# A transformer block in fp32 on one core: the weighted values of each attention step in two halves, with a score tile and a tile for the maxima between them

## The chip, the cores and the metric

The kernel runs on one core of a Trainium2 chip. Its time is the device time of one execution in microseconds; the number given is the median of several runs. TensorE (PE in the profile) does the matmuls, with its weight loads shown apart as PEld; VectorE is DVE, ScalarE is ACT, GpSimd is POOL and SyncE is SP.

## The reference

One transformer block with conditioning, 2 sequences of 1024 tokens, width 256, 16 heads of 16, MLP width 1024, all in fp32:

```python
xn = _modulate(_layernorm(x, ln1_w, ln1_b), shift_a, scale_a)
q = (xn @ wq + bq).reshape(B, S, H, hd).transpose(0, 2, 1, 3)      # k, v alike
scores = jnp.einsum('bhqd,bhkd->bhqk', q, k) / math.sqrt(hd)
attn = jax.nn.softmax(scores, axis=-1)
out = jnp.einsum('bhqk,bhkd->bhqd', attn, v)
x = residual + (out.transpose(0, 2, 1, 3).reshape(B, S, D) @ wo + bo)
xn = _modulate(_layernorm(x, ln2_w, ln2_b), shift_f, scale_f)
x = residual + (gelu(xn @ w1 + b1) @ w2 + b2)
```

The shifts and scales come from the conditioning vector. Each row of the scores has its exact maximum subtracted before the exponential.

## The kernel before, in words

The program is written engine by engine; the order of the instructions on each engine is the order of the text, and semaphores tie the engines together. It has three parts: the projections with the first maxima (to about 108 us of the profile), the attention steps (to about 496 us), and the MLP.

The attention works on 8 groups of four heads (`NG`, `HG`). A group has 16 steps (`STEPS`): two halves of 512 queries, and in each half eight chunks of 128 keys. So there are 128 steps. In a step, for each of the four heads j:

- TensorE computes a score tile, 128 keys by 512 queries (`scores_for_exp`, line 507), from bf16 parts stacked over 98 rows. Score tiles use two PSUM banks in turn, so a tile waits for the exponential of the tile two before it (`probs_ready`, line 504). From step 12 of group 6 on (`LAST_MAX_STEP`) there are four banks.
- ScalarE takes the exponential into `probs` (line 852), and counts `probs_ready`.
- TensorE multiplies with the values (line 682): the stationary operand is `v_group`, 128 keys by 32 columns, fp32, and the result goes to the 32 partitions of PSUM that belong to head j. The four heads so lie beside each other in four column strips of the array, and all write bank `PV_BANK`, accumulated over the eight chunks. Each fp32 matmul shows up as two instructions. The last one of a step counts `pv_step`.

Score tiles run one step ahead. The order on TensorE in one step is: tile for the maxima (0, first half), score tile 0 of the next step, maxima tile (0, second half), score tile 1, wait for all four exponentials of this step (line 676), weighted values, score tile 2, maxima (1, first), score tile 3, maxima (1, second). The tiles for the maxima (line 480) are scores with queries in the partitions, 128 by 1024 in two matmuls, for a head of the next group. VectorE reduces each pair to a row maximum (`tile_max`, line 1007) and counts `smax_read`; the pair of banks is free for TensorE after that. They exist for all steps up to step 11 of group 6. At steps 0, 4, 8 and 12 TensorE also turns the eight maxima of a head (`turn_max`, line 494), ScalarE copies them (line 818) and SyncE stores them into the stack.

At the end of a half (steps 7 and 15) ScalarE waits for `pv_step` after its exponential of tile 1 and copies the accumulated sums from `PV_BANK` to `out_t` (lines 881 to 884). TensorE waits for the copy (`out_t_ready`, line 706) and transposes it in four pieces (line 708), and VectorE divides by the row sums (lines 1116 and 1120). GpSimd refills `v_group` after `pv_step` (line 434).

In group 7 TensorE has more work at the end of some steps (`c_early`, and hidden chunks of the MLP): transposes of the attention's output (A, steps 0 and 1), output projection (O, line 591, steps 2 to 5), transposes for the MLP (T, steps 9 to 12), hidden chunks in steps 13 and 14. At step 7 ScalarE computes a square root, with two table loads (line 858).

Of the kernel before, what the change touches and what calls it, by code (L numbers as in the profile page):

```python
# [41 lines left out]
def layer_program(nc, x, cond, ln1_w, ln1_b, ln2_w, ln2_b, wq, bq, wk, bk, wv, bv, wo, bo,  # L42
# [8 lines left out]
    TB = S // P  # L51
    HG = 4
# [14 lines left out]
    with ExitStack() as ctx:  # L67
        def sb(name, shape, dt):
            return ctx.enter_context(nc.sbuf_tensor(name, shape, dt))

        def sem(name):
            return ctx.enter_context(nc.semaphore(name))
# [4 lines left out]
        v_group = sb("v_group", [P, TB, HG, 32], F32)  # L77
# [66 lines left out]
        probs = work[:, :].rearrange("p (a j q) -> p a j q", a=2, j=HG)  # L144
# [3 lines left out]
        psum = ctx.enter_context(nc.psum_tensor("psum", [P, 8, 512], F32))  # L148
        ST_BANK, PV_BANK, MISC_BANK = 4, 6, 7
# [25 lines left out]
        pv_step = sem("pv_step")  # L175
# [103 lines left out]
        def slot_of(group):  # L279

            return (group % SLOTS) * (HG * 2 * S)
# [171 lines left out]
        def _(pe):  # L453
# [22 lines left out]
            def scores_for_max(tile, slot, j, qc, half):  # L476

                if half == 0 and tile >= 2:
                    pe.wait_ge(smax_read, tile - 1)
                last = nc.tensor.matmul(  # L480
                    psum[:, 2 * (qc % 2) + half, :],
                    stack_flat[0:KS, head_in_stack(slot, j, 0, qc * P, P)],
                    stack_flat[0:KS, head_in_stack(slot, j, 1, half * 512, 512)],
                    start=True, stop=True)
                if half == 1:
                    last.then_inc(smax_psum, 1)

            def turn_max(head, j):

                if head:  # L490

                    pe.wait_ge(neg_t_ready, head)
                pe.wait_ge(neg_ready, head + 1)
                nc.tensor.transpose(psum[0:16, MISC_BANK, 0:64].bitcast(BF16),  # L494
                                    neg_max[:, j % 2, :, :].rearrange("p a t -> p (a t)"),
                                    ident_bf[:, :]).then_inc(misc_psum, 1)

            def scores_for_exp(slot, step, j, tile):

                half, kc = divmod(step, TB)  # L500
                same = [u for u in range(max(tile - HG, 0), tile) if st_bank(u) == st_bank(tile)]
                if same:

                    pe.wait_ge(probs_ready, same[-1] + 1)
                elif tile > HG:
                    pe.wait_ge(smax_read, NG * HG * TB)
                last = nc.tensor.matmul(  # L507
                    psum[:, st_bank(tile), :],
                    stack_flat[0:KS + 2, head_in_stack(slot, j, 1, kc * P, P)],
                    stack_flat[0:KS + 2, head_in_stack(slot, j, 0, half * 512, 512)],  # L510
                    start=True, stop=True)
                last.then_inc(st_psum, 1)
                return last
# [13 lines left out]
            for i, (kind, b, tg, c) in enumerate(a_jobs):  # L527
# [9 lines left out]
                if kind == "T":  # L537
                    pe.wait_ge(xhat_ready, 4 * tg + 4)
                    for t in range(4):
                        last = nc.tensor.transpose(psum[:, bank, t * P:(t + 1) * P],  # L540
                                                   xhat[:, 4 * tg + t, c * P:(c + 1) * P], ident[:, :])
# [3 lines left out]
                if kind in "QK":  # L545
                    pe.wait_ge(wqk_in, 32)
                    w = wq_sb if kind == "Q" else wk_sb
                    for k in range(DC):
                        last = nc.tensor.matmul(psum[:, bank, :], w[:, k, c * P:(c + 1) * P],  # L549
                                                xn_t[:, k, tg * 512:(tg + 1) * 512],  # L550
                                                start=(k == 0), stop=(k == DC - 1))
                else:
                    pe.wait_ge(wv_in, 16)
                    for t in range(2):
                        token = (4 * tg + 2 * c + t) * P
                        for k in range(DC):
                            last = nc.tensor.matmul(psum[:, bank, t * D:(t + 1) * D],  # L557
                                                    xn_t[:, k, token:token + P], wv_sb[:, k, :],
                                                    start=(k == 0), stop=(k == DC - 1))
# [86 lines left out]
            def group_steps(group):  # L646


                more = group + 1 < NG
                slot, next_slot = slot_of(group), slot_of(group + 1)  # L650
                for step in range(STEPS):
                    ahead = (group + 1) * HG + 1 + step // 4
                    ahead_group, ahead_j = divmod(ahead, HG)
                    qc = (2 * step) % TB
                    last_of_group = step + 1 == STEPS

                    def next_scores(j):
                        if last_of_group and not more:
                            return
                        if last_of_group:  # L660
                            pe.wait_ge(max_row_in[j], 32 * (group + 2))
                        scores_for_exp(next_slot if last_of_group else slot, (step + 1) % STEPS, j,
                                       (group * STEPS + step + 1) * HG + j)

                    def max_scores(tile, half):
                        if ahead < NG * HG:
                            scores_for_max(ahead * TB + qc + tile, slot_of(ahead_group), ahead_j, qc + tile, half)

                    if step % 4 == 0 and ahead < NG * HG:
                        pe.wait_ge(stack_in[ahead_j], 16 * NTERM * (ahead_group + 1))  # L670
                    max_scores(0, 0)
                    next_scores(0)
                    max_scores(0, 1)
                    next_scores(1)

                    pe.wait_ge(probs_ready, (group * STEPS + step + 1) * HG)
                    if step == 0 or step == 4:
                        pe.wait_ge(v_group_ready, group * 2 + 1 + step // 4)
                    if step % TB == 0 and (group or step):
                        pe.wait_ge(out_t_ready, group * 2 + step // TB)  # L680
                    for j in range(HG):
                        last = nc.tensor.matmul(psum[32 * j:32 * j + 32, PV_BANK, :],  # L682
                                                v_group[:, step % TB, j, :], probs[:, step % 2, j, :],
                                                start=(step % TB == 0), stop=(step % TB == TB - 1))
                    last.then_inc(pv_step, 1)
                    next_scores(2)
                    max_scores(1, 0)
                    next_scores(3)
                    max_scores(1, 1)
                    if step % 4 == 0 and more:  # L690
                        if step % TB == 0 and (group or step):

                            pe.wait_ge(attn_ready, group * 2 + step // TB)
                        turn_max((group + 1) * HG + step // 4, step // 4)
                    if step % TB == TB - 1:

                        half = step // TB
                        if more:
                            pe.wait_ge(neg_t_ready, (group + 1) * HG + 2 * half + 2)
                        else:  # L700
                            pe.wait_ge(attn_ready, group * 2 + half)
                        if last_of_group and not more:

                            pe.wait_ge(probs_ready, NG * STEPS * HG)
                            hidden_chunk(0, 2)
                        pe.wait_ge(out_t_ready, group * 2 + half + 1)
                        for t in range(4):
                            last = nc.tensor.transpose(psum[:, MISC_BANK, t * P:(t + 1) * P],  # L708
                                                       out_t[:, t * P:(t + 1) * P], ident[:, :])
                        last.then_inc(misc_psum, 1)  # L710
                    if more:
                        continue
                    if step == 0:

                        pe.wait_ge(smax_read, NG * HG * TB)
                        pe.wait_ge(attn_ready, NG)
                        pe.wait_ge(late_in, 16 * 4)
                    for job in c_early.get(step, ()):
                        if job in A_OF_GROUP_6:
                            pe.wait_ge(attn_ready, 2 * (NG - 1))  # L720
                        c_job(*job)
                    if step in HIDDEN_STEPS:

                        pe.wait_ge(xn2_ready, DC * 2)
                        pe.wait_ge(w_split, 2)
                        pe.wait_ge(*c_read("T", 1, HIDDEN_STEPS[step]))
                        hidden_chunk(0, HIDDEN_STEPS[step])
# [451 lines left out]
```

## Time and profile before

| | |
|---|---|
| median of 3 runs | 600.1 us (599.95 to 600.34) |
| span of the profiled execution | 600.4 us |
| TensorE busy | 559.7 us (93%), 2882 matmuls |
| VectorE busy | 430.4 us (72%) |
| ScalarE busy | 365.2 us (61%) |
| GpSimd busy | 80.0 us (13%) |

In a row of the timeline stand the start and the length in us, the engine, the line, the operation, what it writes and reads, the shapes, how many instructions are merged into the row, and in square brackets the idle time of the engine before it with what ended it. Matmuls are pipelined and their ends are modelled, so intervals between starts say more than busy times do.

### The profile page before, as it was taken

How to read it: one execution, taken by the hardware profiler on the slowest of the kernel's cores; microseconds unless marked ns; L12 is line 12 of the kernel's file. 1: busy time of each engine (PE TensorE's matmuls, PEld its weight loads, DVE VectorE, ACT ScalarE, POOL GpSimd, SP SyncE). 2: the span in 40 equal slices, each digit the busy share in tenths (PEclk: the TensorE clock that was granted, in tenths of full speed). 3: DMA queues.
4: the chain of work that ended last, by engine and by line, in shares of the span. 5: the costliest groups of instructions: out<-in, count | busy, mean ns of one | idle time of the engine just before them, and what ended most of it. 6: DMA issues, size and time to landing. Idle time of an engine off the chain costs nothing.

```text
span 600.4 us, 8067 instructions
## 1 busy us (share of the span) xinstructions
PE 559.7 (93%) x2882; PEld 241.6 (40%) x2882; DVE 430.4 (72%) x582; ACT 365.2 (61%) x684; POOL 80.0 (13%) x73
## 2 busy tenths in 40 slices
PE   2688888899999999999999999999989899999996
PEld 2345335232222222222222222222225337788885
DVE  6677889788888888888888888888823456861461
ACT  1251535677777777777777777777786874442240
POOL 9141258400000000100000000040031000000000
PEclk9997989999999999999999999999999999999999
DMA  8516111221122112121131122100000000010111
GB/s 269 177 29 103 27 27 29 36 44 28 29 39 41 28 27 39 29 41 28 30 53 28 28 36 46 28 0 2 2 0 2 1 1 1 1 35 0 35 35 35
DMA packets 21848, 22.00 MB, mean 37 GB/s; under 512 B 8594, under 2 KB 14900, under 8 KB 21812
## 3 DMA queue, kind: packets, MB, share of 16 engines
q1 hardware_dynamic: 20476, 19.95, 17.1%
q10 hardware_dynamic: 1336, 1.58, 0.8%
q8 instruction: 21, 0.34, 0.2%
q14 instruction: 15, 0.12, 0.1%
HBM read 6.70 MB, written 2.10 MB: 15 GB/s over the span
## 4 chain that ended last, share of the span: by engine, by line
PE 84%; DVE 9%; ACT 4%; issue 1%; DMA 0%; POOL 0%; DVEq 0%; SPq 0%; ACTq 0%
PE psum L682 21%; PE psum L507 20%; PE psum L480 18%; PE psum L604 15%; DVE row_max L1007 4%; PE psum L549 3%; DVE attn_sb L953 3%; PE psum L591 2%; ACT work L852 2%; PE psum L557 2%; PE psum L708 1%; PE psum L494 1%; DVE neg_max L1013 1%; DVE neg_max L1016 1%; PE psum L642 1%
## 5 line engine op out<-in xcount | busy, mean ns | idle before, releaser
L1007 DVE TENSOR_REDUCE row_max<-psum 128x1 f32<-128x1024 f32 x256 | 302.3, 1219 | 64.1 <-PE psum L480 62.6
L852 ACT ACTIVATE work<-psum 128x512 f32<-128x512 f32 x512 | 276.9, 596 | 92.0 <-PE psum L507 87.2
L507 PE MATMUL psum<-stack 98*128 98x512 bf16 x512 | 189.3, 383 | 1.4 <-ACT v_all L807 1.0
L480 PE MATMUL psum<-stack 96*128 96x512 bf16 x512 | 176.8, 383 | 11.1 <-DVE row_max L1007 7.8
L682 PE MATMUL psum<-work,v_group 128*32 128x512 f32 x1024 | 136.4, 605 | 3.1 <-ACT work L852 2.8
L507 PEld LDWEIGHTS psum<-stack 98*128 98x128 bf16 x512 | 47.9, 97 | 175.2 <-ACT work L852 141.9
L480 PEld LDWEIGHTS psum<-stack 96*128 96x128 bf16 x512 | 49.0, 98 | 54.4 <-DVE row_max L1007 16.3
L416 POOL TENSOR_TENSOR v_group<-v_all,bv_wide 128x272 f32 (+1 forms) x16 | 12.1, 760 | 316.8 <-PE psum L682 316.8
L682 PEld LDWEIGHTS psum<-work,v_group 128*32 128x32 f32 x1024 | 20.1, 108 | 44.8 <-issue 35.1
L1139 DVE CAST hid_high<-hid_full 128x512 fp32r<-128x512 f32 x32 | 13.5, 422 | 32.8 <-ACT hid_full L906 32.4
L906 ACT ACTIVATE hid_full<-psum,cols 128x512 f32<-128x512 f32 x32 | 21.5, 690 | 18.8 <-PE psum L604 18.8
L604 PE MATMUL psum<-xn_high,w_high 128*128 (+1 forms) x64 | 26.1, 408 | 0.0
L915 ACT ACTIVATE mlp_out_t<-psum,cols 128x512 f32<-128x512 f32 x8 | 5.5, 689 | 32.4 <-PE psum L604 32.4
L604 PE MATMUL psum<-hid_high,w_high 128*128 128x512 f32 x64 | 25.0, 391 | 0.0
L604 PE MATMUL psum<-xn_high,w_low 128*128 (+1 forms) x64 | 25.0, 390 | 0.0
L604 PE MATMUL psum<-xn_low,w_high 128*128 (+1 forms) x64 | 25.0, 390 | 0.0
L604 PE MATMUL psum<-hid_high,w_low 128*128 128x512 f32 x64 | 24.9, 389 | 0.0
L604 PE MATMUL psum<-hid_low,w_high 128*128 128x512 f32 x64 | 24.9, 389 | 0.0
L1141 DVE TENSOR_TENSOR hid_low<-hid_full,hid_high 128x512 fp32r<-128x512 f32 x32 | 22.2, 692 | 1.1
L389 POOL TENSOR_TENSOR parts<-rest,parts 128x512 bf16<-128x512 f32 x16 | 18.5, 1160 | 21.0 <-ACT parts L796 21.0
L549 PE MATMUL psum<-work,wq_sb 128*128 128x512 f32 x32 | 17.0, 658 | 3.7 <-ACT work L774 1.9
L549 PE MATMUL psum<-work,wk_sb 128*128 128x512 f32 x32 | 17.9, 690 | 0.0
(89 smaller groups left out, 433.5 us busy)
## 6 DMA issues: line engine op xcount, KB each, us to landing
stack<-parts SPq DMA_DIRECT2D x192, 64.0 KB, 2.4
w_sb<-in_L_cond_w SPq DMA_DIRECT2D x2, 1024.0 KB, 9.6
out_dram<-x_sb SPq DMA_DIRECT2D x8, 256.0 KB, 2.2
x_sb<-in_x ACTq DMA_DIRECT2D x2, 512.0 KB, 5.9
x_sb<-in_x SPq DMA_DIRECT2D x2, 512.0 KB, 7.4
stack<-neg_max_t SPq DMA_DIRECT2D x64, 2.0 KB
wt_sb<-in_L_cond_wt_attn ACTq DMA_DIRECT2D x1, 512.0 KB, 6.3
wt_sb<-in_L_cond_wt_ffn SPq DMA_DIRECT2D x1, 512.0 KB, 8.7
```

The source lines that it names most:

```text
L389: nc.gpsimd.tensor_tensor(parts[:, side + 2, token_slice(b, c, tg)], rest[:, i % 2, :], parts[:, side + 1, token_slice(b, c, tg)], ALU.sub ...
L480: last = nc.tensor.matmul(psum[:, 2 * (qc % 2) + half, :], stack_flat[0:KS, head_in_stack(slot, j, 0, qc * P, P)], stack_flat[0:KS, head_i ...
L507: last = nc.tensor.matmul(psum[:, st_bank(tile), :], stack_flat[0:KS + 2, head_in_stack(slot, j, 1, kc * P, P)], stack_flat[0:KS + 2, head ...
L549: last = nc.tensor.matmul(psum[:, bank, :], w[:, k, c * P:(c + 1) * P], xn_t[:, k, tg * 512:(tg + 1) * 512], start=(k == 0), stop=(k == DC ...
L604: mm = nc.tensor.matmul(out, w[a], x[b], start=first and i == 0, stop=last and i == 2)
L682: last = nc.tensor.matmul(psum[32 * j:32 * j + 32, PV_BANK, :], v_group[:, step % TB, j, :], probs[:, step % 2, j, :], start=(step % TB == ...
L852: nc.scalar.activation(probs[:, tile // HG % 2, tile % HG, :], psum[:, st_bank(tile), :], ACT.Exp, scale=SCALE).then_inc(probs_ready, 1)
L906: nc.scalar.activation(hid_full[:, f % HID_RING, :], psum[:, f % 4, :], ACT.Gelu, bias=cols[:, B1 + f:B1 + f + 1]).then_inc(hid_full_ready, 1)
L953: nc.vector.tensor_scalar(xhat[:, t, :], x_sb[:, t, :], mean_var[:, t, 0:1], rstd[:, t:t + 1], ALU.subtract, ALU.mult).then_inc(xhat_ready, 1)
L1007: nc.vector.reduce_max(row_max[:, j % 2, qc:qc + 1], psum[:, at:at + 2, :].rearrange("p a q -> p (a q)"), AX_X).then_inc(smax_read, 1)
L1139: nc.vector.tensor_copy(hid_high[:, f, :], hid_full[:, f % HID_RING, :]).then_inc(hid_high_ready, 1)
L1141: nc.vector.tensor_tensor(hid_low[:, f, :], hid_full[:, f % HID_RING, :], hid_high[:, f, :], ALU.subtract).then_inc(hid_ready, 1)
```

## The change

The matmuls of line 682 are cut along the queries. The first four (each again two instructions) do queries 0 to 255; then come score tile 2 and the first matmul of the second tile for the maxima; then four matmuls do queries 256 to 511, and the last of these counts `pv_step`. Score tile 3 and the rest follow as before. The start of an accumulation is marked at the first half of the bank only. Nothing changes on the other engines.

```diff
@@ -678,13 +678,18 @@
                         pe.wait_ge(v_group_ready, group * 2 + 1 + step // 4)
                     if step % TB == 0 and (group or step):
                         pe.wait_ge(out_t_ready, group * 2 + step // TB)
-                    for j in range(HG):
-                        last = nc.tensor.matmul(psum[32 * j:32 * j + 32, PV_BANK, :],
-                                                v_group[:, step % TB, j, :], probs[:, step % 2, j, :],
-                                                start=(step % TB == 0), stop=(step % TB == TB - 1))
-                    last.then_inc(pv_step, 1)
+                    def weighted_values(queries):
+                        for j in range(HG):
+                            last = nc.tensor.matmul(psum[32 * j:32 * j + 32, PV_BANK, queries],
+                                                    v_group[:, step % TB, j, :], probs[:, step % 2, j, queries],
+                                                    start=(step % TB == 0 and queries.start == 0),
+                                                    stop=(step % TB == TB - 1), skip_group_check=True)
+                        return last
+
+                    weighted_values(slice(0, 256))
                     next_scores(2)
                     max_scores(1, 0)
+                    weighted_values(slice(256, 512)).then_inc(pv_step, 1)
                     next_scores(3)
                     max_scores(1, 1)
                     if step % 4 == 0 and more:
```

## Rows read from the trace of the kernel before

**Rows 1.** The page: span, TensorE's busy time, one of the costliest groups.
```profile
span 600.4 us, 8067 instructions
PE 559.7 (93%) x2882; PEld 241.6 (40%) x2882; DVE 430.4 (72%) x582; ACT 365.2 (61%) x684; POOL 80.0 (13%) x73
...
L852 ACT ACTIVATE work<-psum 128x512 f32<-128x512 f32 x512 | 276.9, 596 | 92.0 <-PE psum L507 87.2
```
**Rows 2.** The chain that ended last, its shares by line.
```profile
by line: PE psum L682 20.8%; PE psum L507 19.8%; PE psum L480 18.1%; PE psum L604 14.6%; DVE row_max L1007 3.5%; PE psum L549 3.2%; DVE attn_sb L953 2.6%; PE psum L591 2.3%; ACT work L852 2.2%; PE psum L557 2.0%; issue 1.1%; PE psum L708 1.
```
**Rows 3.** Busy us: stretch, length, PE, PEld, DVE, ACT, POOL, clock, DMA share, GB/s.
```profile
255.90:304.00 48.10, 48.02 (x270) 13.76 (x269) 40.05 (x44) 36.17 (x71) 1.52 (x2) 1.00 0.21 34
```
**Rows 4.** The timeline, steps 14 and 15 of group 6, without maxima.
```profile
441.66 1.07 PE L682 MATMUL psum<-work,v_group 128*32 128x512 f32 x8 [0.53 <-ACT work L852]
...
444.23 1.06 PE L682 MATMUL psum<-work,v_group 128*32 128x512 f32 x8 [0.53 <-ACT work L852]
...
445.36 0.58 ACT L884 COPY rest<-psum 128x512 f32<-128x512 f32 x1 [0.20 <-PE psum L682]
...
446.09 0.63 PE L708 MATMUL psum<-ident,rest 128*128 128x128 f32 x4 [0.26 <-ACT rest L884]
```
**Rows 5.** The timeline, one plain step of group 4.
```profile
286.98 0.10 PEld L507 LDWEIGHTS psum<-stack 98*128 98x128 bf16 x1 [0.84 <-ACT work L852]
286.99 0.39 PE L507 MATMUL psum<-stack 98*128 98x512 bf16 x1
...
287.21 0.38 PE L480 MATMUL psum<-stack 96*128 96x512 bf16 x1
...
287.41 2.23 ACT L852 ACTIVATE work<-psum 128x512 f32<-128x512 f32 x4 [0.65 <-PE psum L507]
...
288.07 2.36 DVE L1007 TENSOR_REDUCE row_max<-psum 128x1 f32<-128x1024 f32 x2 [0.53 <-PE psum L480]
...
288.30 0.38 PE L480 MATMUL psum<-stack 96*128 96x512 bf16 x1
...
288.55 0.39 PE L507 MATMUL psum<-stack 98*128 98x512 bf16 x1
288.87 0.16 PEld L682 LDWEIGHTS psum<-work,v_group 128*32 128x32 f32 x8 [0.23 <-issue]
288.87 1.06 PE L682 MATMUL psum<-work,v_group 128*32 128x512 f32 x8
```
**Rows 6.** The timeline of TensorE in two short windows: the first and second wave.
```profile
285.99 0.64 PE L682 MATMUL psum<-work,v_group 128*32 128x512 f32 x4
...
286.44 0.61 PE L682 MATMUL psum<-work,v_group 128*32 128x512 f32 x4
```
**Rows 7.** The timeline, step 4 of group 7, with a job of the output projection.
```profile
460.11 1.08 ACT L852 ACTIVATE work<-psum 128x512 f32<-128x512 f32 x2 [1.14 <-PE psum L507]
...
461.60 1.68 PE L591 MATMUL psum<-wo_sb,attn_t 128*128 128x256 f32 x7
```
**Rows 8.** TensorE's timeline: where the weighted values of four steps of a group start.
```profile
267.73 1.06 PE L682 MATMUL psum<-work,v_group 128*32 128x512 f32 x8
...
270.83 1.07 PE L682 MATMUL psum<-work,v_group 128*32 128x512 f32 x8
...
279.89 1.06 PE L682 MATMUL psum<-work,v_group 128*32 128x512 f32 x8
...
283.10 1.07 PE L682 MATMUL psum<-work,v_group 128*32 128x512 f32 x8
```
**Rows 9.** The timeline, the end of a half of group 4 and the step after.
```profile
300.70 1.07 PE L682 MATMUL psum<-work,v_group 128*32 128x512 f32 x8
...
301.84 0.58 ACT L884 COPY rest<-psum 128x512 f32<-128x512 f32 x1 [0.37 <-PE psum L682]
...
302.58 0.61 PE L708 MATMUL psum<-ident,rest 128*128 128x128 f32 x4
...
306.23 0.10 PEld L480 LDWEIGHTS psum<-stack 96*128 96x128 bf16 x1 [0.18 <-DVE row_max L1007]
```

## The prediction

> **What bounds the kernel now.** I read the page first, then the chain, then the table by stretches, then the timeline of single steps. The span is 600.4 us and TensorE is busy for 559.7 us of it [rows 1]. The chain that ended last is TensorE work for the most part: the three lines of the attention steps, 682, 507 and 480, carry 20.8%, 19.8% and 18.1% of it [rows 2]. In the stretch of one whole group of 16 steps (48.1 us) TensorE is busy for 48.02 us while VectorE has 40.05 and ScalarE 36.17, at a granted clock of 1.00, which is the 2.4 GHz level [rows 3]. So in the steps that also compute maxima, TensorE sets the pace and the other two have room. There are 108 such steps: six whole groups, and steps 0 to 11 of group 6 (`ahead < NG * HG`). The other 20 steps compute no maxima. There a step is 2.56 us, and TensorE stands idle for 0.53 us of it until ScalarE's exponentials are done [rows 4].
>
> **One plain step, taken apart.** From one start of the weighted values to the next it is 288.87 - 285.99 = 2.88 us [rows 5, 6]. The eight matmuls of line 682 (four heads in four column strips, each fp32 matmul as two instructions) take 286.99 - 285.99 = 1.00 us [rows 5, 6] up to the start of the next score tile. They run in two waves of four: the second starts at 286.44, 0.45 us after the first, and four of one wave start within 0.02 us, the first wave being busy for 0.64 us where one such matmul is 0.62 at most [rows 6]. A full-array matmul of 512 columns follows the one before at 0.22 us (286.99 to 287.21 [rows 5]); the fp32 matmuls of 256 columns in line 591 also have a start every (1.68 - 0.38) / 6 = 0.217 us [rows 7]. A wave of 512 columns is therefore 0.43 us, and one of 256 columns 0.22.
> What is left over is the price of going between the two kinds of work. Into the strips: 288.55 to 288.87 is 0.32 us, against 0.22 between two score tiles, so 0.10 more. Out of them: 286.44 to 286.99 is 0.55 = 0.02 + 0.43 + 0.10. The weight load of the next score tile starts at 286.98, at the same time as its matmul, after 0.84 us without any load [rows 5]: it was not pulled under the matmuls in the strips. One visit to the strips costs 0.20 us beyond its columns.
> The last term is a wait: 288.30 to 288.55 is 0.25 us and not 0.22 [rows 5]. ScalarE's fourth exponential had only just freed the bank; ScalarE ran all four as one piece of 2.23 us from 287.41, after 0.65 us of idle time.
>
> **The change, part by part.**
> 1. Columns. The same 512 queries are streamed in both versions: 0 us. The instructions of line 682 double, from 8 to 16 per step; four of them start within 0.02 us, so two more waves' stagger is 0.04 us.
> 2. A second visit to the strips: +0.10 in and +0.10 out, 0.20 us per step. It lies on TensorE's own path, beside nothing. From its first matmul to the next tile, half a visit is 0.02 + 0.22 + 0.02 + 0.22 + 0.10 = 0.58 us.
> 3. The eight extra weight loads. Today eight loads together are 0.16 us [rows 5], and the second wave's are under the first wave of 0.43 us. A first wave of 0.22 us still covers them. Cost 0; if it did not, at most 0.16 - 0.02 = 0.14 us twice a step.
> 4. The order of ready tiles. Score tile 2 of the next step comes 0.42 us earlier (after half a visit), tile 3 comes 0.26 us later (1.70 us after the first weighted value, where it is 1.00 + 2 x 0.22 = 1.44 now). The fourth exponential now ends 0.42 + 0.60 = 1.02 us after the start of tile 3 (the first number is 286.99 to 287.41 [rows 5], the second the mean of one exponential [rows 1]), and the score tile that reuses its bank comes 5 x 0.22 = 1.10 us after tile 3. The wait of 0.03 us goes. What is late next is nothing: 0.08 us is left.
> Sum for a plain step: +0.04 + 0.20 - 0.03 = +0.21; over 108 steps +23.
> 5. VectorE's waits. One step in eight has a row of waits for the maxima: 283.10 - 279.89 = 3.21 us after a half's end where the same step without the wait is 270.83 - 267.73 = 3.10 [rows 8], and the load at 306.23 waited for VectorE [rows 9]. TensorE's own path between the two points grows by 0.24, so the 0.11 us are covered. 14 of these, with smaller ones of the same kind, give back 2 us. The tile of maxima between the halves is computed 0.42 us earlier, and here the room is smaller: VectorE's two reductions from 288.07 take 2.36 us [rows 5], so the first ends at 289.25, and the tile that overwrites its banks would start at 288.87 + 0.58 + 0.22 = 289.67. No wait, with 0.4 us left.
> 6. The copy of the sums (line 884, ScalarE), at the end of each half of a group. It waits for `pv_step`, which now comes from the second half's last matmul. Today it starts 301.84 - 300.70 = 1.14 us after the first weighted value and takes 0.58; TensorE's four transposes start at 302.58, 0.16 us after it ends, without waiting [rows 9]. After the change the second half starts at 0.58 + 0.22 + 0.32 = 1.12 us, and its two waves are 0.22 us each and not 0.43, so the copy starts at 1.12 + 1.14 - 2 x 0.21 = 1.84 and ends at 2.42. The transposes could start after tile 3 and the last tile for the maxima, at 1.12 + 0.58 + 2 x 0.22 = 2.14, but a transpose that has waited for this copy starts 446.09 - (445.36 + 0.58) = 0.15 us after it [rows 4]: 2.57. So a new wait of 0.43 us, with four transposes, the following step's score tiles and through them its weighted values queued behind it on TensorE. It replaces a wait that wasn't there. 13 such steps give +5.6, and the one at the end of group 6, in the steps without maxima, +0.45.
> 7. The 20 steps without maxima. Their cycle is fourth exponential, weighted values, score tile, two exponentials. Split, the third exponential can start after the first half, and the fourth after the second: 0.58 + 0.32 + 0.58 + 0.42 + 0.60 + 0.05 = 2.55 us (the 0.05 a guess at the release, from the 0.03 to 0.15 us of the rows above) against 2.56. Nothing gained or lost, except where a piece of the MLP or projection work stands in the step and TensorE is the bound again. The O jobs do that, where ScalarE idles 1.14 us of a step [rows 7], and I take the A jobs, transposes of about half the length, with them. Six of them at +0.21 give 1.3; the four with T jobs and the two with a hidden chunk pass the cycle by about 0.1 each: 0.7.
> Sum: 23 (part 2 and 4: 108 x 0.21 = 22.7) - 2 + 6 + 2 = +29. In 27 of the 108 steps the turned maxima stand ahead of score tile 1 and give the exponential its time already; I take it that they have no wait of 0.03 us to lose: 27 x 0.03 = 0.8, and the sum is +29.8. The profiled execution is 600.4 us; it would be 630.2. The median of the runs is 0.3 below it: **630.0 us**.
>
> **A rule weighed.** The rows have 0.10 us each way between full-array work and the strips, and no weight load ahead in either direction [rows 5]. The Trainium skill, "TensorE: Matmul & The Clock Gate", section "Architectural detail", says that TensorE's queue can pull weight loads ahead of matmuls in flight; by that a second visit would be free, and the sum would lose 108 x 0.20 us. "TensorEngine Tiling (Array Packing)", section "Key Properties", says that a change of tiling mode, not of tile alone, drains the engine; by that each visit is paid twice. This case's trace sides with the second.
>
> **The rivals.**
> A. The second visit is free, or nearly. Then a plain step loses only its 0.03 us wait, 108 times, and the 2 us of VectorE waits: 600.1 - 5.3 = 594.8 us if the copy of part 6 is also covered. That needs the added cost under about 0.03 us per step. Against it: 0.10 us in and 0.10 out stand in every step of the trace. Chance 3%. With the copy's wait kept it is 594.8 + 6 = 600.8, no change: 3%.
> B. The split visits cost what I say, but the copy doesn't hold up TensorE, because the transposes' wait is absorbed in waits that would follow anyway (score tile 0 for the third exponential). 630.0 - 6 = 624: 20%.
> C. The forecast, 626 to 634: 52%.
> D. Weight loads show. A wave of 0.22 us is too short for four loads behind it and for the next four. Between 0.05 and 0.14 us more per step: 128 x 0.05 to 128 x 0.10 is 6 to 13 us, so 636 to 643. For it: eight loads in 0.16 us leave only 0.06 us. Against: they start before the second wave needs them. 12%.
> E. ScalarE becomes the bound: the 0.08 us of part 4 are too little, and score tile 1 of each step waits for the late fourth exponential. At 0.05 us beyond the slack this is 108 x 0.05 = 5 us: 635. 7%.
> F. The change isn't what it says: the two halves are issued next to each other, so that no second visit takes place, and only 0.04 us of stagger is added, 128 x 0.04 = 5, so 605: 3%.
> The range leaves out A, F and the upper part of D: **620 to 638 us**. Faster by over 0.2% (about what a measurement here can tell from no change) has 3%, within it 3%, slower 94%.
>
> **What would show it.** In the profile after: eight matmuls of line 682's counterpart in 0.58 us up to the following score tile, twice per step; a plain step of 3.09 to 3.10 us; gaps of 0.32 us into both halves; the steps at a half's end near 3.97 us with the transposes released by ScalarE's copy; no wait for the fourth exponential at score tile 1; the steps without maxima still at 2.55. I am wrong if the second entry costs under 0.05 us, if a half visit takes over 0.65 us (weights), or if TensorE shows waits for `probs_ready` in the steps with maxima.

## The result and the profile after

The changed kernel takes 630.66 us (median of 5 runs, 630.04 to 633.55), the kernel before 600.14 us in the same series. The ratio is 1.0509, with a 95% interval of 1.0485 to 1.0532: 30.5 us slower. The forecast was 630.0: a loss of 29.8 us by its sum of parts, and of 29.9 between the medians.

The page of the changed kernel, with the lines that answer to [rows 1]. Line 682 is now 683, and the exponentials of line 852 stand at 857.

```profile
span 631.8 us, 10115 instructions
PE 590.7 (94%) x3906; PEld 259.2 (41%) x3906; DVE 431.5 (68%) x582; ACT 377.4 (60%) x684; POOL 80.0 (13%) x73
```

TensorE shows 31 us more of busy time, although it streams the same columns. The 1024 instructions more are the same work cut smaller, and the modelled ends of the matmuls cover gaps between them, so "busy" is no measure of work here. VectorE and ScalarE do the same instructions as before, in more time. (ScalarE's busy time rises by 12 us, though one exponential still takes 596 ns on average: the exponentials overlap less, so the same ones cover more time.) The table by stretches says where the time lies (first the kernel before, then the changed one, each from the first weighted values to the last; the columns are as in [rows 3]):

```profile
110.80:495.40 384.60, 377.95 (x2133) 115.13 (x2132) 294.10 (x350) 287.92 (x554) 24.96 (x21) 1.00 0.16 25
```
```profile
110.80:527.00 416.20, 409.15 (x3157) 132.65 (x3156) 295.56 (x350) 300.08 (x554) 24.91 (x21) 1.00 0.15 24
```

The attention steps take 416.2 us where they took 384.6; ahead of them lie 110.8 us in both, behind them 600.4 - 495.4 = 105.0 and 631.8 - 527.0 = 104.8 us. So the steps hold 31.6 us more, and with 0.2 us less behind them the profiled execution is 31.4 us longer. The profiled execution of the changed kernel is the longest of its five: in each of them the time is 1.8 us above the span, so the span of 631.8 belongs to the run of 633.55 us. Next, one plain step of the changed kernel, from TensorE's timeline, against [rows 5]:

```profile
274.68 0.64 PE L683 MATMUL psum<-work,v_group 128*32 128x256 f32 x8
275.25 0.39 PE L507 MATMUL psum<-stack 98*128 98x512 bf16 x1
275.48 0.38 PE L480 MATMUL psum<-stack 96*128 96x512 bf16 x1
275.79 0.64 PE L683 MATMUL psum<-work,v_group 128*32 128x256 f32 x8
276.36 0.39 PE L507 MATMUL psum<-stack 98*128 98x512 bf16 x1
...
277.24 0.38 PE L480 MATMUL psum<-stack 96*128 96x512 bf16 x1
277.46 0.38 PE L507 MATMUL psum<-stack 98*128 98x512 bf16 x1
277.77 0.42 PE L683 MATMUL psum<-work,v_group 128*32 128x256 f32 x4
```

(The view ends inside the last row, so it shows four of its eight matmuls.) The step is 277.77 - 274.68 = 3.09 us. Each half visit is 0.57 us up to the next tile (274.68 to 275.25, 275.79 to 276.36), each way in is 0.31 (275.48 to 275.79, 277.46 to 277.77). The wait for the fourth exponential is gone: 277.24 to 277.46 is 0.22, where [rows 5] had 0.25.

Then the end of a half, against [rows 9]:

```profile
290.38 0.64 PE L683 MATMUL psum<-work,v_group 128*32 128x256 f32 x8
...
292.20 0.59 ACT L889 COPY rest<-psum 128x512 f32<-128x512 f32 x1 [1.00 <-PE psum L683]
292.29 0.38 PE L480 MATMUL psum<-stack 96*128 96x512 bf16 x1
...
292.93 0.63 PE L713 MATMUL psum<-ident,rest 128*128 128x128 f32 x4 [0.26 <-ACT rest L889]
...
294.36 0.64 PE L683 MATMUL psum<-work,v_group 128*32 128x256 f32 x8
```

The copy starts 1.82 us after the first weighted value (forecast 1.84), the transposes 2.55 us after it (2.57), and are released by it. They stand 292.93 - 292.29 = 0.64 us behind the tile before them, of which 0.22 is that tile: a wait of 0.42 us. The step is 294.36 - 290.38 = 3.98 us, where it was 3.30 us in the trace of before: the next weighted values after those of 300.70 [rows 9] start at 304.00.

### The profile page after: what moved, and what is told of

Same layout as the page of the kernel before. It is cut to its first block, busy times and chain, and to the rows that moved or that the text cites. A ratio compares the mean times of both kernels' runs of the same rounds, so it can differ in the third digit from the quotient of the medians.

```text
span 631.8 us, 10115 instructions
## 1 busy us (share of the span) xinstructions
PE 590.7 (94%) x3906; PEld 259.2 (41%) x3906; DVE 431.5 (68%) x582; ACT 377.4 (60%) x684; POOL 80.0 (13%) x73
## 4 chain that ended last, share of the span: by engine, by line
PE 85%; DVE 9%; ACT 3%; issue 1%; DMA 0%; POOL 0%; DVEq 0%; SPq 0%; ACTq 0%
PE psum L683 23%; PE psum L507 21%; PE psum L480 17%; PE psum L604 14%; DVE row_max L1012 3%; PE psum L549 3%; DVE attn_sb L958 2%; PE psum L591 2%; PE psum L557 2%; PE psum L713 2%; ACT rest L889 1%; ACT work L857 1%; DVE neg_max L1018 1%; PE psum L494 1%; PE psum L583 1%
## 5 line engine op out<-in xcount | busy, mean ns | idle before, releaser
L857 ACT ACTIVATE work<-psum 128x512 f32<-128x512 f32 x512 | 289.2, 596 | 101.8 <-PE psum L507 91.6
L507 PE MATMUL psum<-stack 98*128 98x512 bf16 x512 | 193.6, 385 | 1.6 <-ACT v_all L812 1.0
L683 PE MATMUL psum<-work,v_group 128*32 128x256 f32 x2048 | 163.4, 391 | 1.0 <-ACT work L857 1.0
L683 PEld LDWEIGHTS psum<-work,v_group 128*32 128x32 f32 x2048 | 40.4, 108 | 93.8 <-issue 88.0
L889 ACT COPY rest<-psum 128x512 f32<-128x512 f32 x16 | 9.3, 584 | 15.9 <-PE psum L683 15.9
```

The costliest lines, as they stand in the source:

```text
L507: last = nc.tensor.matmul(psum[:, st_bank(tile), :], stack_flat[0:KS + 2, head_in_stack(slot, j, 1, kc * P, P)], stack_flat[0:KS + 2, head ...
L683: last = nc.tensor.matmul(psum[32 * j:32 * j + 32, PV_BANK, queries], v_group[:, step % TB, j, :], probs[:, step % 2, j, queries], start=( ...
L857: nc.scalar.activation(probs[:, tile // HG % 2, tile % HG, :], psum[:, st_bank(tile), :], ACT.Exp, scale=SCALE).then_inc(probs_ready, 1)
L889: nc.scalar.copy(out_t, psum[:, PV_BANK, :]).then_inc(out_t_ready, 1)
```

## The experiments

Each kernel is an edit of the changed kernel or of the kernel before, as named.

**The halves behind one another** (changed kernel).

```diff
                     weighted_values(slice(0, 256))
+                    weighted_values(slice(256, 512)).then_inc(pv_step, 1)
                     next_scores(2)
                     max_scores(1, 0)
-                    weighted_values(slice(256, 512)).then_inc(pv_step, 1)
```

> The split alone: both halves of 256 queries are issued one behind the other, and then score tile 2, the maxima, score tile 3 as before. The theory (a second visit to the column strips costs 0.20 us, the split itself only the stagger of eight more instructions, 0.04 us): a plain step of 2.92 to 2.93 us, 600.1 + 128 x 0.04 = 605 us. The rival, that smaller matmuls or twice as many instructions cost the time: 625 to 631 us, with the eight pairs spread over more than 1.2 us.

Measured: 600.92 us, ratio to the kernel before 1.0008 (0.9999 to 1.0018). Its timeline:

```profile
288.26 1.07 PE L683 MATMUL psum<-work,v_group 128*32 128x256 f32 x16
...
289.26 0.39 PE L507 MATMUL psum<-stack 98*128 98x512 bf16 x1
```

Sixteen instructions in four waves take 1.00 us up to the next tile, what eight in two waves took. So neither the split nor the instructions cost anything that can be measured, and even my 0.04 us of stagger was too much: four of the 605 us are missing. The stagger (four starts of a wave, 7 ns apart) is paid once per visit, between its first wave and its second. The long visit of the kernel with one visit in two steps, below, shows it: its four waves start at 303.52, 303.98, 304.40 and 304.83, which is 454, 429 and 429 ns apart, and 429 is what a wave's columns take.

**The halves behind one another only in steps 7 and 15** (changed kernel).

```diff
                     weighted_values(slice(0, 256))
+                    if step % TB == TB - 1:
+                        weighted_values(slice(256, 512)).then_inc(pv_step, 1)
                     next_scores(2)
                     max_scores(1, 0)
-                    weighted_values(slice(256, 512)).then_inc(pv_step, 1)
+                    if step % TB != TB - 1:
+                        weighted_values(slice(256, 512)).then_inc(pv_step, 1)
```

> The changed kernel, but in the steps that end a half (7 and 15) the two halves stay together, ahead of score tile 2. The theory (there the second visit costs 0.20 us and the late copy holds the transposes up for another 0.4): these steps fall from 3.98 to about 3.34 us, 13 x 0.64 + 0.45 = 9 us less, of which VectorE's waits in the step behind may take back 1.4: 622 to 623 us. The rival, that the copy's wait would be absorbed anyway: only the visits go, 14 x 0.2 = 3 us, 628 us.

Measured: 622.54 us, ratio 1.0362 (1.0339 to 1.0384). That is 8.1 us less than the changed kernel by the medians and 8.8 by the ratios. In its timeline a half's end:

```profile
286.22 1.07 PE L683 MATMUL psum<-work,v_group 128*32 128x256 f32 x16
...
288.10 0.61 PE L716 MATMUL psum<-ident,rest 128*128 128x128 f32 x4
...
289.52 0.64 PE L683 MATMUL psum<-work,v_group 128*32 128x256 f32 x8
```

The transposes start 1.88 us after the first weighted value without a wait, as they did before the change (300.70 to 302.58 [rows 9]), and the step is 3.30 us again and not 3.98. The second visits alone would be 16 x 0.2 = 3 us; the other 5 to 6 are 14 late copies that TensorE no longer waits for, at 0.42 us each. The copy's wait (part 6 of the prediction) is shown, and its size: rival B is out.

**The weighted values on the full array, whole** (kernel before) **and split** (changed kernel).

```diff
-                    for j in range(HG):
-                        last = nc.tensor.matmul(psum[32 * j:32 * j + 32, PV_BANK, :],
-                                                v_group[:, step % TB, j, :], probs[:, step % 2, j, :],
-                                                start=(step % TB == 0), stop=(step % TB == TB - 1))
+                    last = nc.tensor.matmul(psum[:, PV_BANK, :],
+                                            v_group[:, step % TB, :, :].rearrange("p j w -> p (j w)"),
+                                            probs[:, step % 2, 0, :],
+                                            start=(step % TB == 0), stop=(step % TB == TB - 1))
```

> The kernel before, with the weighted values as one full-array matmul of 512 queries in place of the four in column strips: the values of all four heads are weighted with the first head's probabilities, so three heads' probabilities go unused. The columns that TensorE streams stay the same (2 x 0.43 us). The theory (0.10 us in and 0.10 us out belong to the change between full array and strips): both gaps go, score tile 1 to the weighted values 0.22 us and not 0.32, the visit 0.87 us and not 1.00, a plain step 2.64 us, in all 570 to 578 us, with VectorE's waits a little longer. The rival, that the gaps come from going between bf16 and fp32 or from the wait for the exponentials: both gaps stay, 595 to 600 us.

> The changed kernel, with the weighted values of each half as one full-array matmul of 256 queries (same part left out as in the kernel of full-array matmuls without the split: three heads' probabilities). The theory: with no change of tiling the second visit is free, so a plain step is within 0.03 us of the unsplit full-array kernel's, and only the late copy at the half's ends is left, 14 x 0.1 to 0.4 us: 0 to 6 us above the unsplit one. The rival, that any second interleaving costs 0.2 us: 25 us or more above it.

Measured: whole 577.82 us, ratio 0.9616 (0.9597 to 0.9634); split 581.66 us, ratio 0.9700 (0.9672 to 0.9728). The timeline of the whole one, a plain step:

```profile
262.10 0.39 PE L507 MATMUL psum<-stack 98*128 98x512 bf16 x1
262.10 0.42 PEld L681 LDWEIGHTS psum<-work,v_group 128*128 128x128 f32 x2
262.33 1.02 PE L681 MATMUL psum<-work,v_group 128*128 128x512 f32 x2
262.76 0.10 PEld L507 LDWEIGHTS psum<-stack 98*128 98x128 bf16 x1 [0.24 <-ACT work L852]
263.19 0.38 PE L507 MATMUL psum<-stack 98*128 98x512 bf16 x1
...
264.97 1.02 PE L681 MATMUL psum<-work,v_group 128*128 128x512 f32 x2
```

The weighted values start 0.23 us after the score tile (0.32 in the strips), the next tile 0.86 us after that (1.00), and both weight loads are pulled ahead: that of line 681 starts with the tile before it, that of line 507 at 262.76, 0.43 us before its matmul. The step is 2.64 us, as expected. It is still fp32 between bf16, so that change of type isn't what costs the 0.10 us on each side, and the number of instructions isn't either, as the halves behind one another showed. The 0.10 us belong to going between the full array and the strips. And the split one, in a step that ends a half:

```profile
266.86 0.59 PE L682 MATMUL psum<-work,v_group 128*128 128x256 f32 x2
267.33 0.39 PE L507 MATMUL psum<-stack 98*128 98x512 bf16 x1
...
267.78 0.59 PE L682 MATMUL psum<-work,v_group 128*128 128x256 f32 x2
268.21 0.38 PE L507 MATMUL psum<-stack 98*128 98x512 bf16 x1
...
269.14 0.63 PE L712 MATMUL psum<-ident,rest 128*128 128x128 f32 x4 [0.33 <-ACT rest L888]
```

A half is 0.47 and 0.43 us, together 0.90 against 0.86. The same reordering that costs 30.5 us in strips costs 3.8 us here by the medians (5.0 by the ratios). Most of that is the late copy: from one start of the weighted values to the next, the steps at a half's end take 0.50 us more than in the unsplit kernel, and the steps behind them give 0.2 of it back. A plain step takes 2.67 us where it took 2.65, on average: 0.02 us more, against 0.20 in the strips.

**The cut at 128 queries** (changed kernel, `slice(0, 128)` and `slice(128, 512)`).

> The changed kernel with the cut at 128 queries and not at 256: the first visit streams 128, the second 384. The theory (the price is one more visit, whatever the columns in it): as the changed kernel, 630.7 us, a plain step of 3.09. The rival, that weight loads show behind a short wave (a wave of 128 columns is 0.11 us, and the loads of two waves are 0.16 us): 0.03 to 0.05 us more in each step, 635 to 637 us.

Measured: 635.46 us, ratio 1.0563 (1.0540 to 1.0585), against 1.0509 for the cut at 256: 0.5%, some 3 us more. Its timeline:

```profile
287.60 1.68 ACT L857 ACTIVATE work<-psum 128x512 f32<-128x512 f32 x3
...
287.87 0.43 PE L683 MATMUL psum<-work,v_group 128*32 128x128 f32 x8
288.25 0.10 PEld L507 LDWEIGHTS psum<-stack 98*128 98x128 bf16 x1 [0.22 <-ACT work L857]
...
288.79 0.85 PE L683 MATMUL psum<-work,v_group 128*32 128x384 f32 x8
289.57 0.10 PEld L507 LDWEIGHTS psum<-stack 98*128 98x128 bf16 x1 [0.62 <-ACT work L857]
...
501.60 0.43 PE L683 MATMUL psum<-work,v_group 128*32 128x128 f32 x8 [0.26 <-ACT work L857]
501.96 0.39 PE L507 MATMUL psum<-stack 98*128 98x512 bf16 x1
```

The first visit is 0.38 us, the second 0.78, together 1.16 us; with 256 and 256 they were 0.57 + 0.57 = 1.14 us. The price does not follow the columns. The 0.02 to 0.03 us more, in each step with maxima, are the 3 us.

The time came out where the rival of the weight loads had put it, but by luck: its cause isn't the one at work. Against a visit of 256 columns (0.57 us) each of its two waves streams 128 columns less, 0.107 us, so it should take 0.36 us, and it does take 0.36 wherever no exponential is awaited: in the steps without maxima, where four banks hold scores (501.60 to 501.96), with the same eight loads. In the steps with maxima score tile 2 needs the bank that the exponential started at 287.60 empties. That one takes 0.60 us, ends at 288.20, and the tile's load starts at 288.25, released by ScalarE. Score tile 2 now comes so early that it waits 0.02 to 0.03 us for ScalarE.

**Three visits** (changed kernel).

```diff
-                    weighted_values(slice(0, 256))
+                    weighted_values(slice(0, 128))
                     next_scores(2)
+                    weighted_values(slice(128, 256))
                     max_scores(1, 0)
```

> The dose doubled: three visits of 128, 128 and 256 queries, with score tile 2 behind the first and the maxima behind the second. The theory: the third visit costs as much as the second, 0.23 us, so a plain step of 3.32 to 3.33 us and 108 x 0.23 = 25 us, with the other steps 28 to 30 us over the changed kernel: 658 to 661 us. If weight loads show behind waves of 128 columns, 0.03 to 0.05 us more for each of the two: up to 671 us. If the price of the second visit was mostly a disturbed order of the tiles, the third costs another amount.

Measured: 662.16 us (2 runs), ratio 1.1016 (1.0987 to 1.1046). The third visit adds 0.0507 x 601.2 = 30.5 us, the second had added 0.0509 x 600.1 = 30.5. That these two are equal is chance: the second's have some 6 us of waits for the copy in them and a saved wait of 0.03 us per step, the third's the wait for the exponential that the cut at 128 showed. Step by step they can be compared. A plain step is 3.36 us here and 3.11 with the cut at 128, which has the same first visit: 0.25 us for the third. The second had cost 0.21 net and 0.24 without the saved wait. In the timeline the first visit, the way out with it, is 0.38 us again (300.06 to 300.44), with a load released by ScalarE behind it. The second, of 128 columns too, has no exponential to wait for behind it, and is 0.35 to 0.36 us:

```profile
300.06 0.42 PE L683 MATMUL psum<-work,v_group 128*32 128x128 f32 x8
300.44 0.10 PEld L507 LDWEIGHTS psum<-stack 98*128 98x128 bf16 x1 [0.22 <-ACT work L858]
...
300.77 0.43 PE L683 MATMUL psum<-work,v_group 128*32 128x128 f32 x8
301.12 0.10 PEld L480 LDWEIGHTS psum<-stack 96*128 96x128 bf16 x1 [0.20 <-issue]
```

**One visit in two steps** (kernel before; a third set of probability tiles lies in the weights of the projections and half of `rest`, and TensorE goes into the strips in odd steps only, for both). Of the edit this is TensorE's part; ScalarE's waits for free probability tiles change with it.

```diff
-                    for j in range(HG):
-                        ...
-                    last.then_inc(pv_step, 1)
+                    for s in ([step] if not more else [step - 1, step] if step % 2 else []):
+                        for j in range(HG):
+                            last = nc.tensor.matmul(psum[32 * j:32 * j + 32, PV_BANK, :],
+                                                    v_group[:, s % TB, j, :], probs_of(group * STEPS + s, j),
+                                                    start=(s % TB == 0), stop=(s % TB == TB - 1))
+                        last.then_inc(pv_step, 1)
```

> The other way round: in groups 0 to 6 TensorE goes into the strips once in two steps, for the weighted values of both, with a third set of tiles for the probabilities in memory that is free then. The theory: one visit less in 54 pairs of steps with maxima saves 0.23 us each, 12 us: 588 us. The rival: ScalarE has only two banks of scores ahead and stands idle through a visit of 1.9 us, 8 exponentials x 0.49 us + 1.9 + 0.42 - 2 x 0.49 = 5.3 us and more for a pair that would take 5.5, so it becomes the bound at once and gives most of the gain back: 594 to 602 us, with TensorE waiting for exponentials in the step without a visit.

Measured: 640.44 us, ratio 1.0640 (1.0596 to 1.0684). Both expectations fell. The visit did what it should (303.52 to 305.38, 1.86 us for 16 instructions, where two visits are 2.00), but a pair of steps here is 309.85 - 303.52 = 6.33 us (four of a group's eight pairs; the others are longer still, 6.74 and 7.36 us):

```profile
303.52 0.62 PE L689 MATMUL psum<-wq_sb,v_group 128*32 128x512 f32 x1
...
305.38 0.39 PE L512 MATMUL psum<-stack 98*128 98x512 bf16 x1
...
305.80 1.09 ACT L859 ACTIVATE work<-psum 128x512 f32<-128x512 f32 x2 [1.34 <-PE psum L512]
...
306.46 4.63 DVE L1017 TENSOR_REDUCE row_max<-psum 128x1 f32<-128x1024 f32 x4 [1.71 <-PE psum L485]
...
308.87 0.39 PE L485 MATMUL psum<-stack 96*128 96x512 bf16 x1 [0.17 <-DVE row_max L1017]
...
309.85 1.07 PE L689 MATMUL psum<-work,v_group 128*32 128x512 f32 x8
```

VectorE has four reductions of together 4.63 us in a pair and only two pairs of banks ahead; the long visit leaves it idle for 1.71 us, and 4.63 + 1.71 = 6.34 is the pair. ScalarE loses 1.34 us in the same way, and TensorE waits for it once in the pair too. I had looked at ScalarE alone. Of one visit in two steps, one and two per step, one per step is the fastest here.

**The turned maxima inside the visit** (kernel before). The turning at line 494 has a stationary operand of 16 columns; between two full tiles it takes 0.31 us in and 0.16 out (in the changed kernel 453.37, 453.68 and 453.84 are the three starts). Three kernels move it right behind the weighted values: of steps 4 and 12, of all four steps, or of the step after (1, 5, 9, 13).

```diff
                     last.then_inc(pv_step, 1)
+                    if step % 4 == 1 and more:
+                        if step % TB == 1 and (group or step > 1):
+                            pe.wait_ge(attn_ready, group * 2 + step // TB)
+                        turn_max((group + 1) * HG + step // 4, step // 4)
                     next_scores(2)
```

> The kernel before, with the turned maxima (a matmul of 128 columns with a stationary operand of 16 columns, line 494) of steps 4 and 12 moved from between two full-array tiles to right behind the weighted values, into the same visit to the strips. If the price belongs to each change between full array and strips, the turning now pays it too, 0.31 us in and 0.155 out where a full tile takes 0.22, and its own visit goes: the step falls from 3.10 to 2.94 to 2.96 us, 14 of them, 2 us less in all: 598 us. If 16 columns count as another mode than 32, or the price has another cause, the step stays at 3.10 and the time at 600.

> The same at all four steps of a group with turned maxima, 28 in all. At steps 0 and 8 the bank of the turned maxima is free only when VectorE has divided by the row sums, 0.1 us after the weighted values' last column, so there TensorE may wait inside the visit. The theory: 28 x 0.15 less 14 x 0.1 is 2.8 to 4 us less than before: 596 to 597 us, a version faster than both. If the new wait is longer than the visit saved, steps 0 and 8 rise above 3.21 us and the time is 598 to 601.

> The kernel before, with the turned maxima behind the weighted values of steps 1, 5, 9 and 13, in the visit to the strips, so that VectorE's negated maxima are long there. With the turning one step earlier, behind the weighted values of steps 4 and 12, the load came 0.07 us later than a wave's columns allow, with the maxima negated only 0.1 us before. The theory: now nothing is late, the turning starts 0.43 us after the last wave's start and costs its 128 columns and little more; 3.10 falls to 2.95 for the step with it, at all 28 places, and the attention steps are 28 x 0.17 = 4.8 us shorter: 595 to 596 us. The rival, that 0.07 us belong to going from strips of 32 to a stationary operand of 16 columns: 28 x 0.1, 597 to 598 us, and the distance from the last wave stays 0.50.

Measured: 600.24 us, ratio 0.9992 (0.9977 to 1.0006); 600.33 us, ratio 0.9996 (0.9983 to 1.0010); 600.89 us, ratio 0.9995 (0.9983 to 1.0006). None can be told from no change. Half of the 28 places gained nothing at all: behind a half's end (steps 0 and 8) the step is 3.21 us in all three traces, as it was before. For the other half the last one's timeline shows why, two steps of it:

```profile
217.18 1.07 PE L682 MATMUL psum<-work,v_group 128*32 128x512 f32 x8
...
219.19 0.10 PEld L480 LDWEIGHTS psum<-stack 96*128 96x128 bf16 x1 [0.47 <-DVE row_max L1006]
...
220.17 1.07 PE L682 MATMUL psum<-work,v_group 128*32 128x512 f32 x8
...
221.06 0.22 PE L494 MATMUL psum<-ident_bf,neg_max 128*16 128x128 bf16 x1
...
223.09 1.06 PE L682 MATMUL psum<-work,v_group 128*32 128x512 f32 x8
```

Inside the visit the turning is nearly free: its step is 223.09 - 220.17 = 2.92 us against 2.88 without one. But the step before, now without a turning, is 220.17 - 217.18 = 2.99 and not 2.88. There VectorE negates the maxima between its reductions and comes late with the bank (the load at 219.19 waited for it). Before, the turning had stood in that very gap. So half of the 0.22 us that the turning had cost there is now a wait for VectorE. The move into steps 4 and 12 brought 3.10 down to 3.01, 14 times, which is 1.3 us and too little to be measured here.

## Why the prediction was right, and where it was not

- What bounds the kernel: right. VectorE's busy time in the attention steps stayed (294.1 and 295.6 us), ScalarE's exponentials still take 596 ns each, and the time came from TensorE's own path.
- The second visit (part 2): right in place and nearly in size. The sum of parts 1, 2 and 4 was +0.21 per plain step, and 3.09 - 2.88 = 0.21 is measured. The full-array pair shows that it is the change between full array and strips, and three visits show that it repeats. The turning of the maxima, a single bf16 matmul with 16 stationary columns, pays the same between two full tiles (0.31 us in and 0.16 out, of which its 128 columns are a quarter of 0.22), so it takes neither fp32 nor eight instructions.
- The columns and instructions (part 1): mis-sized. It had 0.04 us per step for eight more instructions; with the halves together these cost 0.00. The 0.02 us of stagger are paid once in each visit, so a visit costs 0.23 to 0.24 us and not 0.20. The two errors cancel for this change, since it has one more visit and two more waves.
- The weight loads (part 3): right. The 0.16 us are covered at 256 columns, and at 128 too, where a visit behind which nothing waits for ScalarE takes the 0.36 us of its columns and its way out. Rival D is out. What the cut at 128 does bring is a wait of score tile 2 for an exponential, of 0.02 to 0.03 us.
- The fourth exponential (part 4): right, the wait of 0.03 us is gone and none came. Score tile 2 has little room too: with the cut at 128 it comes 0.19 us earlier, and waits.
- VectorE's waits (part 5): right for the 0.11 us behind a half's end (3.35 us now, the same as a step with turned maxima elsewhere). The "smaller ones of the same kind" did not go: step 14 of a group, 2.96 us before against 2.88, is 3.16 now against 3.09. The 2 us given back were 1.6: twelve steps gave 0.1 each, and the first steps of groups 0 and 6, where TensorE waited longer before (3.87 and 3.61 us), did not grow at all.
- The copy (part 6): right to 0.02 us in each of its times, and confirmed by the kernel that takes the late copy away.
- The steps without maxima (part 7): right for the plain ones (2.54 us), for the O jobs (3.94 against 3.70) and the T jobs (2.65 against 2.56). Step 7 of group 7 was forecast at nothing and is 6.69 us against 5.46 in the profiled execution: this term, put at nothing, is the one that missed by over 1 us. There TensorE idles through a table load of ScalarE's, in both kernels, and came back at the lower clock in this one. The transposes behind the idle time with the table by stretches, the changed kernel, then the kernel before:

```profile
502.65 1.07 PE L713 MATMUL psum<-ident,rest 128*128 128x128 f32 x4 [1.30 <-ACT rest L889]
...
502.60:506.20 3.60, 3.55 (x17) 2.71 (x17) 3.56 (x12) 2.54 (x4) 0.00 (x0) 0.53 0.00 0
```
```profile
473.27 0.63 PE L708 MATMUL psum<-ident,rest 128*128 128x128 f32 x4 [1.55 <-ACT rest L884]
...
473.20:475.60 2.40, 1.96 (x18) 1.49 (x19) 2.40 (x9) 2.39 (x4) 0.00 (x0) 1.00 0.00 0
```

The granted clock is 0.53 for 3.6 us, mostly 1.2 GHz, and four transposes last 1.07 us there, where they last 0.63 before. The idle time ahead of it is 1.30 us, less than the 1.55 us ahead of the same transposes in the kernel before, where the clock stayed at 1.00. The other traces don't settle what decides. The clock fell at this place in four of the twelve: here, with the cut at 128 and with three visits (1.30 us of idle time in each), and with one visit in two steps (1.55 us), whose group 7 has the order of the kernel before. It stayed at 1.00 in the other eight, with 1.55 to 1.60 us. So the split order isn't needed for the fall; whether it makes it likelier stays open, and so does how many of the other executions had it.

- The last step from the profile to the median (0.3 us less): it compared a profiled span with the median of other executions. The forecast of the profiled span, 630.2, stands against 631.8, 1.2 of them the slow stretch; the median run has a span of 628.9. That the forecast of the time, 630.0, is within 0.7 us of 630.66 is in part luck, as the five executions alone differ by 3.5 us.

Of the rule weighed: with full-array matmuls throughout the same order costs 3.8 us, with strips between them 30.5. The Trainium skill, "TensorEngine Tiling (Array Packing)", section "Key Properties", says that a change of tiling mode drains the engine, and these runs agree that the change has a price. On the full array the weight load of the next tile starts ahead of its matmul (by 0.43 us, at 262.76); behind the strips it starts with it (286.98 and 286.99 [rows 5]). The Trainium skill, "TensorE: Matmul & The Clock Gate", section "Architectural detail", says that the queue can pull weight loads ahead of matmuls in flight; the traces agree on the full array, and show no load ahead from full array to strips or back. Whether the 0.10 us each way are the drain itself or the weight load that then lies bare can't be told from these runs, as both always came together.

## What to carry to other kernels

Count how often TensorE changes between full-array matmuls and column strips: here each round trip cost 0.23 to 0.25 us, whatever the columns in it, while splitting matmuls inside one visit was free. Before interleaving small pieces to feed another engine, read whether that engine's idle time is on the path at all; here it wasn't. And look at who waits for the last piece: a result that was complete later made the transposes behind its copy wait for 0.4 us. When a measured time matches a rival's, check the rival's rows as well: the 3 us of the cut at 128 matched the weight loads, and were a wait for ScalarE. Gathering visits has its own limit, which is how much work the other engines have stored in PSUM.

## What was not expected of the hardware

- Sixteen strip instructions in four waves took the same 1.00 us as eight in two: the 0.02 us of staggered starts were paid only between a visit's first wave and its second.
- Eight weight loads of 32 columns stayed hidden even in a visit of two waves of 128 columns: it took 0.36 us where nothing else was awaited, as much less than the visit of 256 (0.57) as its columns are fewer.
- A matmul with 16 stationary columns behind the 32-column strips cost 0.04 us per step, where between full tiles it took 0.31 + 0.16 us less the 0.22 of a tile, 0.25 us: from the strips it paid no second change.
- Two visits' work in one (1.86 us) made the kernel 6% slower, since VectorE then idled for 1.71 us per pair.
- After the same 1.55 us of idle time ahead of the same transposes the granted clock fell to the lower level in one trace (one visit in two steps) and stayed at 1.00 in six. After 1.30 us it fell in three of three.
